# Two-layer block on one core: attention phase with TensorE's program written out, score tiles beside query-major heads, and the values product between the second and third score tile

## The chip, the cores and the metric

One core of a Trainium2 chip runs the whole program in one launch. The metric is the device time of one execution in microseconds; the time before is the median of three runs. A core has five engines with a queue each: TensorE (PE; PEld are its weight loads), VectorE (DVE), ScalarE (ACT), GpSimd (POOL) and SyncE (SP, which issues most of the transfers). They run side by side and wait for each other through semaphores.

## The reference

The program computes two layers: a selective scan with a mixture of experts, and then attention with ALiBi bias beside a second mixture of experts. Only the attention of the second layer matters here: 4 sequences of 1024 tokens, 16 heads of 16 columns.

```python
qkv = (x @ Wqkv + bqkv).reshape(B, L, 3, n_heads, head_dim)
q, k, v = (qkv[:, :, 0], qkv[:, :, 1], qkv[:, :, 2])
scores = jnp.einsum('bqhd,bkhd->bhqk', q, k) / math.sqrt(head_dim)
bias = -jnp.abs(pos[None, :] - pos[:, None]).astype(jnp.float32)
scores = scores + slopes[None, :, None, None] * bias[None, None]
probs = jax.nn.softmax(scores, axis=-1)
out = jnp.einsum('bhqk,bkhd->bqhd', probs, v).reshape(B, L, D)
return out @ Wout + bout
```

## The kernel before, in words

The function `attention` works on 32 pairs of heads (`PAIRS`), one after the other; `p` counts them and `s = p % 4` is the ring slot of their operands. The two heads of a pair lie on the two halves of TensorE's rows: head 0 on rows 0 to 63, head 1 on rows 64 to 127. Their matmuls use separate row groups of the array, so two of them can run side by side.

Each score is computed twice. **Query-major** units (`first`, lines 1308 to 1325, matmuls of lines 1317 and 1323) put 128 queries on the partitions and 512 keys on the columns, for both heads of the pair at once, into PSUM banks 0 and 1 (key half 0) or 2 and 3 (key half 1). VectorE takes the row maximum of both banks with one reduction (`maximum`, line 1431) and frees the banks (`s1_read`). There are 16 units in a pair: 8 query blocks, two halves each. When the 16th is reduced, VectorE closes the maxima with four small operations (lines 1435 to 1443), and SP sends them by eight small transfers into the operand `q_stack` of the pair (line 1219). **Key-major** units (`second`, lines 1332 to 1348, matmuls of lines 1340 and 1346) put 128 keys on the partitions and 512 queries on the columns and subtract the maximum by way of two more operand rows. Key block `kb` (0 to 7) has four such tiles, c0 to c3: c0 and c1 are heads 0 and 1 of query half 0, c2 and c3 those of half 1. They go round three PSUM banks (`SCORE_BANKS`); a tile may be written when the exponential of the tile three places back has read its bank (`score_free`; at a pair's start the places are 2, 1 and 3). ScalarE takes the exponential of each tile (line 1405) into `prob`. The **values product** (`values`, line 1359) multiplies the four tiles of a key block with the values matrix and sums over the key blocks in bank 6; it is a column-tiled product over all 128 rows, eight matmul instructions long. After the last key block of a pair VectorE copies bank 6 out (line 1469), and the next pair's first values product waits for that copy (`o_read`).

In either kind a unit on the diagonal consists of up to two pieces (keys on one side and on the other) and two small bf16 products for the 128 x 128 diagonal block; any other unit is one matmul of 512 columns for each head. Query-major units of key half 0 have the diagonal for query blocks 0 to 3, those of half 1 for 4 to 7; key-major units likewise by their key block.

TensorE's order is written out by hand. The query-major work runs ahead of the key-major work: beside key block `kb` of pair `p` stand two query-major units of `ahead(kb)`: units 8 to 15 of pair p+1 beside blocks 0 to 3, units 0 to 7 of pair p+2 beside blocks 4 to 7. `scores` issues, for a key block, c0 and c1 together (piece by piece, head 0 then head 1), then both query-major units, then c2 and c3 together; `values` of the block before follows. `over_pairs` (line 1174 has the branch) runs 28 pairs in a hardware loop of seven rounds with four pairs each, with semaphore targets in registers, and the last four pairs written out with constants. ScalarE, VectorE, POOL and SP use the same helper. VectorE's own order in a key block is the two maxima of that block; behind block 7 come two additions of expert rows (lines 1421 and 1425), then the maxima of block 0 of the next pair, then the copy of bank 6.

Of the kernel before, what the change touches and what calls it, by code (L numbers as in the profile page):

```python
# [7 lines left out]
F22 = mybir.dt.float32r  # L8
# [4 lines left out]
P = 128  # L13
# [121 lines left out]
def reusable(i):  # L135

    return i + 1
# [977 lines left out]
FIRST_ROWS = PART_ROWS + BIAS_ROWS  # L1115
STACK = FIRST_ROWS + MAX_ROWS
ROW_TILE = P // 2
# [3 lines left out]
QT = SEQ // P  # L1121
PAIRS = BATCH * HEADS // 2
RING = 4
# [5 lines left out]
SCORE_BANKS = (4, 5, 7)  # L1129
# [3 lines left out]
def attention(nc, signals, X, v, q_dram, k_dram, bias_dram, o_dram, s_dram, route, y_dram, w, const):  # L1133

    UNITS = 2 * QT
    SCORES = 4 * QT
    with phase(nc, signals) as stack:
        m = stack.memory
        qs = [m.sb(f"q_stack{s}", [P, SEQ]) for s in range(RING)]
        ks = [m.sb(f"k_stack{s}", [P, 2, SEQ]) for s in range(RING)]  # L1140
        tri_k = [m.sb(f"tri_by_key{s}", [P, 2, P], BF16) for s in range(RING)]
# [142 lines left out]
        def first_ranges(qb, half):  # L1284

            lo, hi, cut = half * 512, half * 512 + 512, P * (qb + 1)
            out = []
            if lo < min(cut, hi):
                out.append((0, lo, min(cut, hi)))
            if max(cut, lo) < hi:  # L1290
                out.append((1, max(cut, lo), hi))
            return out

        def second_ranges(kb, half):

            lo, hi, cut = half * 512, half * 512 + 512, kb * P
            out = []
            if max(cut, lo) < hi:
                out.append((0, max(cut, lo), hi))
            if lo < min(cut, hi):  # L1300
                out.append((1, lo, min(cut, hi)))
            return out

        @block.tensor
        def _(pe):
            T = nc.tensor
            pe.wait_ge(tables_loaded, TABLES)
            pe.sem_inc(pv_done, 2)

            def first(p, s, u):  # L1310

                qb, half = u // 2, u % 2
                pe.wait_ge(s1_read, reusable(p * UNITS + u))
                for n, (side, a, b) in enumerate(first_ranges(qb, half)):
                    for h in range(2):
                        tile = head_rows(h, 0, FIRST_ROWS)
                        last = T.matmul(ps[:, 2 * half + h, a - half * 512:b - half * 512], qs[s][tile, qb * P:(qb + 1) * P].bitcast(F22),  # L1317
                                        ks[s][tile, side, a:b].bitcast(F22), start=n == 0, stop=True, skip_group_check=True)
                if half == qb // 4:
                    for part_no in range(2):  # L1320
                        for h in range(2):
                            tile = head_rows(h, 0, ROW_TILE)
                            last = T.matmul(ps[:, 2 * half + h, qb % 4 * P:qb % 4 * P + P], tri_q[tile, part_no, :],  # L1323
                                            tri_k[s][tile, part_no, :], start=False, stop=True, skip_group_check=True)
                last.then_inc(s1_done, 1)
# [6 lines left out]
            def second(p, s, kb, half):  # L1332

                u = (kb * 2 + half) * 2
                banks = [SCORE_BANKS[(u + h) % 3] for h in range(2)]
                pe.wait_ge(exp_ready, score_free(p, u + 1))
                for n, (side, a, b) in enumerate(second_ranges(kb, half)):
                    for h in range(2):
                        tile = head_rows(h)
                        last = T.matmul(ps[:, banks[h], a - half * 512:b - half * 512], ks[s][tile, side, kb * P:(kb + 1) * P].bitcast(F22),  # L1340
                                        qs[s][tile, a:b].bitcast(F22), start=n == 0, stop=True, skip_group_check=True)
                if half == kb // 4:
                    for part_no in range(2):
                        for h in range(2):
                            tile = head_rows(h, 0, ROW_TILE)
                            last = T.matmul(ps[:, banks[h], kb % 4 * P:kb % 4 * P + P], tri_k[s][tile, part_no, :],  # L1346
                                            tri_q[tile, part_no, :], start=False, stop=True, skip_group_check=True)
                last.then_inc(s2_done, 1)

            def values(p, s, kb):  # L1350
                n = p * QT + kb
                pe.wait_ge(exp_ready, n * 4 + 4 + EXP_BASE)
                if kb == 0:
                    pe.wait_ge(v_ready, p + 1)
                    pe.wait_ge(o_read, p + 1)
                for half in range(2):
                    for h in range(2):
                        c = 2 * half + h
                        last = T.matmul(ps[32 * c:32 * c + 32, 6, :], vs[s % 2][:, h, kb, :], prob[kb % 2][:, c, :],  # L1359
                                        start=(kb == 0), stop=(kb == QT - 1))  # L1360
                last.then_inc(pv_done, 1)

            def scores(p, s, turn, kb, more):

                if kb == 0:
                    pe.wait_ge(max_loaded[s % 2], (p // 2) * MAX_LOADS + MAX_LOADS)
                second(p, s, kb, 0)
                for d, u in ahead(kb, more):
                    slot = (s + d) % RING
                    if u == 0:  # L1370
                        pe.wait_ge(stack_loaded[slot], (turn + (s + d) // RING) * STACK_LOADS + STACK_LOADS)
                    first(p + d, slot, u)
                second(p, s, kb, 1)

            def body(p, s, turn, more=2):

                for kb in range(1, QT):
                    scores(p, s, turn, kb, more)
                    values(p, s, kb - 1)
                if more:  # L1380
                    scores(p + 1, (s + 1) % RING, turn + (s + 1) // RING, 0, 2 if more == 2 and not isinstance(p, int) else more - 1)
                values(p, s, QT - 1)

            pe.wait_ge(stack_loaded[0], STACK_LOADS)
            for u in range(UNITS):
                first(0, 0, u)
            pe.wait_ge(stack_loaded[1], STACK_LOADS)
            for u in range(LEAD):
                first(1, 1, u)
            scores(0, 0, 0, 0, 2)  # L1390
            over_pairs(pe, body)

        @block.scalar
        def _(act):
            act.sem_inc(exp_ready, EXP_BASE)

            def body(p, s, turn, more=2):
                for kb in range(QT):
                    for c in range(4):
                        u = kb * 4 + c  # L1400
                        if c % 2 == 0:
# [555 lines left out]
```

## Time and profile before

| | |
|---|---|
| median of 3 runs | 2045.06 us (2044.1 to 2046.74) |
| the profiled execution | 2039.67 us |
| its span, first to last instruction | 2037.9 us |
| mean granted TensorE clock | 0.939 |
| busy: PE, DVE, ACT, POOL | 1706.5, 1163.8, 855.2, 318.5 us |

The page cuts the span into 40 slices; each digit is a busy share in tenths, and `PEclk` is the granted clock in tenths. Attention fills the slices from about the 24th to the 39th. Matmuls are pipelined and the profile models their ends, so a matmul's duration includes its latency, and a busy matmul unit is not one at its peak: the distance between the starts of two matmuls says more than the duration of one.

### The profile page before, as it was taken

How to read it: one execution, taken by the hardware profiler on the slowest of the kernel's cores; microseconds unless marked ns; L12 is line 12 of the kernel's file. 1: busy time of each engine (PE TensorE's matmuls, PEld its weight loads, DVE VectorE, ACT ScalarE, POOL GpSimd, SP SyncE). 2: the span in 40 equal slices, each digit the busy share in tenths (PEclk: the TensorE clock that was granted, in tenths of full speed). 3: DMA queues.
4: the chain of work that ended last, by engine and by line, in shares of the span. 5: the costliest groups of instructions: out<-in, count | busy, mean ns of one | idle time of the engine just before them, and what ended most of it. 6: DMA issues, size and time to landing. Idle time of an engine off the chain costs nothing. (4 is left out here: it accounts for less than half of the span.)

```text
span 2037.9 us, 37778 instructions
## 1 busy us (share of the span) xinstructions
PE 1706.5 (84%) x11472; PEld 1043.7 (51%) x11473; DVE 1163.8 (57%) x1727; ACT 855.2 (42%) x1616; POOL 318.5 (16%) x512
## 2 busy tenths in 40 slices
PE   4449899999997996919699379999999999999946
PEld 3426466666665786804599334444444444444415
DVE  4641222222222676564455279898889898888813
ACT  2212122222222332403344037676767676777740
POOL 0031112211222342000450101111111111111100
PEclk9999899999998998959799669999999999999988
DMA  4152011111112121227444334344444344444116
GB/s 149 41 187 75 30 45 46 45 45 44 46 45 76 42 64 48 82 57 289 162 139 141 74 54 71 71 83 72 83 73 76 72 71 71 77 72 85 31 56 212
DMA packets 108948, 168.24 MB, mean 83 GB/s; under 512 B 22852, under 2 KB 69956, under 8 KB 108460
## 3 DMA queue, kind: packets, MB, share of 16 engines
q1 hardware_dynamic: 98284, 137.87, 26.0%
q0 software_dynamic: 10560, 28.85, 6.3%
q8 instruction: 81, 1.33, 0.3%
q14 instruction: 23, 0.19, 0.0%
HBM read 119.59 MB, written 46.55 MB: 82 GB/s over the span
## 5 line engine op out<-in xcount | busy, mean ns | idle before, releaser
L1405 ACT ACTIVATE prob<-ps_attn 128x512 f32<-128x512 f32 x1024 | 555.9, 595 | 282.7 <-PE ps_attn L1346 209.9
L1431 DVE TENSOR_REDUCE top<-ps_attn 128x2 f32<-128x1024 f32 x512 | 602.3, 1219 | 119.3 <-PE ps_attn L1323 64.7
L1340 PE MATMUL ps_attn<-q_stack,k_stack 54*128 54x512 f32 (+3 forms) x1408 | 264.8, 417 | 50.1 <-issue 14.6
L1340 PEld LDWEIGHTS ps_attn<-q_stack,k_stack 54*128 54x128 f32 x1408 | 120.5, 189 | 327.7 <-ACT prob L1405 303.6
L1359 PE MATMUL ps_attn<-prob,v_stage 128*32 128x512 f32 x2048 | 279.0, 617 | 0.2 <-ACT prob L1405 0.2
L1317 PE MATMUL ps_attn<-k_stack,q_stack 52*128 52x512 f32 (+3 forms) x1408 | 219.8, 390 | 42.5 <-DMA tri_by_key<-in_tri_by_key 33.3
L999 DVE TENSOR_TENSOR hidden<-silu,ps_routed 128x512 f32<-128x512 f32 x72 | 49.5, 687 | 214.7 <-PE ps_routed L927 214.7
L1317 PEld LDWEIGHTS ps_attn<-k_stack,q_stack 52*128 52x128 f32 x1408 | 131.0, 198 | 67.7 <-DMA tri_by_key<-in_tri_by_key 29.0
L927 PE MATMUL ps_routed<-wg,rows_t 128*128 x288 | 137.5, 600 | 1.2 <-ACT rows_t L966 0.7
L936 PE MATMUL ps_routed<-wd,hidden_t 128*128 x576 | 136.2, 379 | 1.0 <-DVE hidden_t L1004 1.0
L927 PE MATMUL ps_routed<-wu,rows_t 128*128 x288 | 136.3, 596 | 0.0
L936 PEld LDWEIGHTS ps_routed<-wd,hidden_t 128*128 128x128 f32 x576 | 109.5, 190 | 46.2 <-issue 35.2
L1258 POOL COPY v_stage<-v 128x128 f32 (+1 forms) x64 | 16.8, 288 | 661.6 <-PE ps_attn L1359 660.8
L1004 DVE COPY hidden_t<-ps_routed 128x512 f32<-128x512 f32 x72 | 49.8, 691 | 116.2 <-PE ps_routed L918 116.2
L976 ACT COPY y_rows<-ps_routed 128x256 f32<-128x256 f32 x72 | 26.8, 373 | 208.0 <-PE ps_routed L936 208.0
L971 ACT ACTIVATE silu<-ps_routed 128x512 f32<-128x512 f32 x72 | 43.0, 597 | 120.4 <-PE ps_routed L927 120.4
L927 PEld LDWEIGHTS ps_routed<-wu,rows_t 128*128 128x128 f32 x288 | 55.3, 192 | 70.0 <-issue 70.0
L895 POOL DMA_INDIRECT rows<-xn_rows_dram,row_tokens x72 | 70.1, 973 | 58.3 <-POOL row_tokens L892 58.3
L1323 PE MATMUL ps_attn<-tri_by_key,tri_by_query 64*128 64x128 bf16 x1024 | 77.2, 231 | 0.0
L1346 PE MATMUL ps_attn<-tri_by_query,tri_by_key 64*128 64x128 bf16 x1024 | 75.1, 225 | 0.0
L288 PE MATMUL ps_route<-ident,xn_stage 128*128 128x128 f32 x128 | 34.3, 369 | 48.7 <-DVE xn_stage L392 48.3
L927 PEld LDWEIGHTS ps_routed<-wg,rows_t 128*128 128x128 f32 x288 | 49.6, 192 | 36.8 <-issue 36.8
(220 smaller groups left out, 2484.4 us busy)
## 6 DMA issues: line engine op xcount, KB each, us to landing
k_stack<-k_dram SPq DMA_DIRECT2D x192, 128.0 KB
y_rows_dram<-y_rows SPq DMA_DIRECT2D x72, 128.0 KB, 1.7
xn_rows_dram<-xn_stage SPq DMA_DIRECT2D x64, 128.0 KB, 1.7
wi_raw<-in_wi SPq DMA_DIRECT2D x8, 1024.0 KB, 5.4
wo_raw<-in_wo SPq DMA_DIRECT2D x8, 1024.0 KB, 7.8
q_dram<-qk_part SPq DMA_DIRECT2D x16, 512.0 KB, 4.1
k_dram<-qk_part SPq DMA_DIRECT2D x16, 512.0 KB, 4.8
q_stack<-q_dram SPq DMA_DIRECT2D x64, 128.0 KB
```

The lines of the kernel that those rows point to most:

```text
L895: nc.gpsimd.indirect_dma_start(xg[s][:], None, xn_dram, bass.IndirectOffsetOnAxis(ap=ids[s][:, 0:1], axis=0)).then_inc(gathered[s], 16)
L927: last = nc.tensor.matmul(ps[:, bank, :], xt[s][:, k, :], wt[:, bass.ds(e, 1), k, :], start=(k == 0), stop=(k == HC - 1))
L936: last = nc.tensor.matmul(ps_y, ht[s][:, c, :], wd[:, bass.ds(e, 1), c, :], start=(c == 0), stop=(c == IC - 1))
L999: nc.vector.tensor_tensor(h[s][:], sg[s][:], ps[:, 2 + s, :], ALU.mult).then_inc(h_ready, 1)
L1004: nc.vector.tensor_copy(ht[s][:], ps_ht[s]).then_inc(ht_ready, 1)
L1317: last = T.matmul(ps[:, 2 * half + h, a - half * 512:b - half * 512], qs[s][tile, qb * P:(qb + 1) * P].bitcast(F22), ks[s][tile, side, a:b ...
L1323: last = T.matmul(ps[:, 2 * half + h, qb % 4 * P:qb % 4 * P + P], tri_q[tile, part_no, :], tri_k[s][tile, part_no, :], start=False, stop=T ...
L1340: last = T.matmul(ps[:, banks[h], a - half * 512:b - half * 512], ks[s][tile, side, kb * P:(kb + 1) * P].bitcast(F22), qs[s][tile, a:b].bi ...
L1346: last = T.matmul(ps[:, banks[h], kb % 4 * P:kb % 4 * P + P], tri_k[s][tile, part_no, :], tri_q[tile, part_no, :], start=False, stop=True, ...
L1359: last = T.matmul(ps[32 * c:32 * c + 32, 6, :], vs[s % 2][:, h, kb, :], prob[kb % 2][:, c, :], start=(kb == 0), stop=(kb == QT - 1))
L1405: nc.scalar.activation(prob[kb % 2][:, c, :], ps[:, SCORE_BANKS[u % 3], :], ACT.Exp, scale=UNIT[c % 2]).then_inc(exp_ready, 1)
L1431: V.reduce_max(top[:, half, :, qb], ps[:, 2 * half:2 * half + 2, :], AX.X).then_inc(s1_read, 1)
```

## The change

TensorE's part of `attention` no longer uses `over_pairs`: the 32 pairs are written out, with constants as semaphore targets. `first` and `second` are cut into single matmuls: `key_major(p, u, step)` is one matmul of one score tile, `query_major(p, u, h, step)` one matmul of one head of a query-major unit. `scores` now does half a key block: for each of its two tiles it issues the tile's steps in turn with the steps of the other head of one query-major unit (c0 beside head 1, c1 beside head 0). Each half does one of the two query-major units. `values` of the block before is issued between the two halves, where it stood behind the second. Each tile signals ScalarE by itself, and ScalarE waits for each; a tile waits for its own bank only. The other engines' programs are as before.

```diff
+            def query_major(p, u, h, step):
...
+                if h == 0 and step == (3 if diagonal else len(ranges) - 1):
+                    mm.then_inc(s1_done, 1)
...
+            def key_major(p, u, step):
...
+                if step == (3 if diagonal else len(ranges) - 1):
+                    mm.then_inc(s2_done, 1)
...
-                second(p, s, kb, 0)
-                for d, u in ahead(kb, more):
-                    slot = (s + d) % RING
+                units = ahead(kb, more)
+                if units:
+                    d, u = units[half]
                     if u == 0:
-                        pe.wait_ge(stack_loaded[slot], (turn + (s + d) // RING) * STACK_LOADS + STACK_LOADS)
-                    first(p + d, slot, u)
-                second(p, s, kb, 1)
...
+                        pe.wait_ge(stack_loaded[(p + d) % RING], ((p + d) // RING + 1) * STACK_LOADS)
+                    pe.wait_ge(s1_read, reusable((p + d) * UNITS + u))
+                for h in range(2):
+                    c = kb * 4 + half * 2 + h
+                    pe.wait_ge(exp_ready, score_free(p, c))
+                    for step in range(4):
+                        key_major(p, c, step)
+                        if units:
+                            query_major(p + d, u, 1 - h, step)
...
-            scores(0, 0, 0, 0, 2)
-            over_pairs(pe, body)
+            for p in range(PAIRS):
+                s, more = p % RING, PAIRS - 1 - p
+                for kb in range(QT):
+                    scores(p, s, kb, more, 0)
+                    if kb > 0:
+                        values(p, s, kb - 1)
+                    elif p > 0:
+                        values(p - 1, (p - 1) % RING, QT - 1)
+                    scores(p, s, kb, more, 1)
+            values(PAIRS - 1, (PAIRS - 1) % RING, QT - 1)
...
-                        if c % 2 == 0:
-                            act.wait_ge(s2_done, (p * SCORES + u) // 2 + 1)
+                        act.wait_ge(s2_done, p * SCORES + u + 1)
```

## Rows read from the trace of the kernel before

**Rows 1.** The page: span, and TensorE and its clock in 40 slices.
```profile
span 2037.9 us, 37778 instructions
...
PE   4449899999997996919699379999999999999946
...
PEclk9999899999998998959799669999999999999988
```

**Rows 2.** Stretches: length, busy us (instructions) of PE, PEld, DVE, ACT, POOL, clock, DMA, GB/s.
```profile
1200.00:1940.00 740.00, 689.87 (x6604) 313.61 (x6604) 630.79 (x700) 533.23 (x983) 81.58 (x180) 0.98 0.40 71
```

**Rows 3.** Waits from 1200 to 1940: who, for whom, total us, times, longest.
```profile
PEld ps_attn L1340 <- ACT prob L1405: 289.0, 469, 1.7
...
PE ps_attn L1340 <- issue: 14.6, 6, 2.7
...
PE ps_attn L1340 <- DMA q_stack<-neg_top_t: 3.7, 8, 0.7
```

**Rows 4.** Instructions on `ps_attn`: durations ns min/median/max, first and last start.
```profile
L1405 ACT ACTIVATE prob<-ps_attn x1024: 589/596/600, 1192.8 to 1962.8; 128x512 f32<-128x512 f32 x171
```

**Rows 5.** Timeline (start, us, what, count, idle before), VectorE, where a pair's maxima close.
```profile
1475.84 0.18 DVE L1435 TENSOR_TENSOR topmost<-top 128x16 f32<-128x16 f32 x1
...
1502.90 0.18 DVE L1435 TENSOR_TENSOR topmost<-top 128x16 f32<-128x16 f32 x1
...
1525.91 0.17 DVE L1435 TENSOR_TENSOR topmost<-top 128x16 f32<-128x16 f32 x1
...
1885.27 0.17 DVE L1435 TENSOR_TENSOR topmost<-top 128x16 f32<-128x16 f32 x1
```

**Rows 6.** Timeline, TensorE's first matmul behind its loop's branch.
```profile
1492.53 0.50 PE L1340 MATMUL ps_attn<-q_stack,k_stack 54*128 54x384 f32 x4 [2.68 <-issue]
```

**Rows 7.** Timeline of one key block in the written-out tail, TensorE and ScalarE.
```profile
1907.20 0.50 PE L1340 MATMUL ps_attn<-q_stack,k_stack 54*128 54x512 f32 x2
...
1907.54 0.45 PE L1317 MATMUL ps_attn<-k_stack,q_stack 52*128 52x128 f32 x4
1907.74 1.09 ACT L1405 ACTIVATE prob<-ps_attn 128x512 f32<-128x512 f32 x2 [0.34 <-PE ps_attn L1340]
...
1907.93 0.47 PE L1317 MATMUL ps_attn<-k_stack,q_stack 52*128 52x512 f32 x2
...
1908.39 0.50 PE L1340 MATMUL ps_attn<-q_stack,k_stack 54*128 54x512 f32 x2
...
1908.95 1.07 PE L1359 MATMUL ps_attn<-prob,v_stage 128*32 128x512 f32 x8
1909.07 1.09 ACT L1405 ACTIVATE prob<-ps_attn 128x512 f32<-128x512 f32 x2 [0.24 <-PE ps_attn L1346]
1909.95 0.19 PEld L1340 LDWEIGHTS ps_attn<-q_stack,k_stack 54*128 54x128 f32 x2 [0.84 <-ACT prob L1405]
```

**Rows 8.** Timeline of the tail, VectorE's maxima, closing and copy, and what follows.
```profile
1893.59 0.29 PE L1323 MATMUL ps_attn<-tri_by_key,tri_by_query 64*128 64x128 bf16 x4
...
1893.92 2.35 DVE L1431 TENSOR_REDUCE top<-ps_attn 128x2 f32<-128x1024 f32 x2 [0.39 <-PE ps_attn L1323]
...
1899.44 0.68 DVE L1469 COPY o_stage<-ps_attn 128x512 f32<-128x512 f32 x1
...
1900.66 1.06 PE L1359 MATMUL ps_attn<-prob,v_stage 128*32 128x512 f32 x8
...
1906.55 1.22 DVE L1431 TENSOR_REDUCE top<-ps_attn 128x2 f32<-128x1024 f32 x1
1907.80 0.18 DVE L1435 TENSOR_TENSOR topmost<-top 128x16 f32<-128x16 f32 x1
...
1908.64 1.18 DVE L1431 TENSOR_REDUCE top<-ps_attn 128x2 f32<-128x1024 f32 x1
```

**Rows 9.** Timeline of TensorE alone where the two row groups are 0.03 us apart.
```profile
1896.48 0.28 PE L1346 MATMUL ps_attn<-tri_by_query,tri_by_key 64*128 64x128 bf16 x3
1896.57 0.48 PE L1317 MATMUL ps_attn<-k_stack,q_stack 52*128 52x512 f32 x1
1896.58 0.22 PE L1346 MATMUL ps_attn<-tri_by_query,tri_by_key 64*128 64x128 bf16 x1
```

More of the change, by code:

```diff
@@ L1308, in _ @@
             pe.sem_inc(pv_done, 2)
[L1310 to L1325, printed above, removed]
+            def query_major(p, u, h, step):
+                s, qb, half = p % RING, u // 2, u % 2
+                bank = ps[:, 2 * half + h, :]
+                ranges, diagonal = first_ranges(qb, half), half == qb // 4
+                if step < len(ranges):
+                    side, a, b = ranges[step]
+                    tile = head_rows(h, 0, FIRST_ROWS)
+                    mm = T.matmul(bank[:, a - half * 512:b - half * 512], qs[s][tile, qb * P:(qb + 1) * P].bitcast(F22),
+                                  ks[s][tile, side, a:b].bitcast(F22), start=step == 0, stop=True, skip_group_check=True)
+                elif diagonal and step >= 2:
+                    tile = head_rows(h, 0, ROW_TILE)
+                    mm = T.matmul(bank[:, qb % 4 * P:qb % 4 * P + P], tri_q[tile, step - 2, :], tri_k[s][tile, step - 2, :],
+                                  start=False, stop=True, skip_group_check=True)
+                if h == 0 and step == (3 if diagonal else len(ranges) - 1):
+                    mm.then_inc(s1_done, 1)
             def score_free(p, u):
@@ L1330, in score_free @@
                 return p * SCORES + before + 1 + EXP_BASE
[L1332 to L1348, printed above, removed]
+            def key_major(p, u, step):
+                s, kb, half, h = p % RING, u // 4, u // 2 % 2, u % 2
+                bank = ps[:, SCORE_BANKS[u % 3], :]
+                ranges, diagonal = second_ranges(kb, half), half == kb // 4
+                if step < len(ranges):
+                    side, a, b = ranges[step]
+                    tile = head_rows(h)
+                    mm = T.matmul(bank[:, a - half * 512:b - half * 512], ks[s][tile, side, kb * P:(kb + 1) * P].bitcast(F22),
+                                  qs[s][tile, a:b].bitcast(F22), start=step == 0, stop=True, skip_group_check=True)
+                elif diagonal and step >= 2:
+                    tile = head_rows(h, 0, ROW_TILE)
+                    mm = T.matmul(bank[:, kb % 4 * P:kb % 4 * P + P], tri_k[s][tile, step - 2, :], tri_q[tile, step - 2, :],
+                                  start=False, stop=True, skip_group_check=True)
+                if step == (3 if diagonal else len(ranges) - 1):
+                    mm.then_inc(s2_done, 1)
@@ L1350, in values, with first @@
+            def first(p, u):
+                pe.wait_ge(s1_read, reusable(p * UNITS + u))
+                for step in range(4):
+                    query_major(p, u, 1, step)
+                    query_major(p, u, 0, step)
             def values(p, s, kb):
@@ L1361, in values, with scores @@
                 last.then_inc(pv_done, 1)
-            def scores(p, s, turn, kb, more):
-                if kb == 0:
+            def scores(p, s, kb, more, half):
+                if kb == 0 and half == 0:
                     pe.wait_ge(max_loaded[s % 2], (p // 2) * MAX_LOADS + MAX_LOADS)
-                second(p, s, kb, 0)
-                for d, u in ahead(kb, more):
-                    slot = (s + d) % RING
+                units = ahead(kb, more)
+                if units:
+                    d, u = units[half]
@@ L1370, in scores @@
                     if u == 0:
-                        pe.wait_ge(stack_loaded[slot], (turn + (s + d) // RING) * STACK_LOADS + STACK_LOADS)
-                    first(p + d, slot, u)
-                second(p, s, kb, 1)
[L1375 to L1382, printed above, removed]
+                        pe.wait_ge(stack_loaded[(p + d) % RING], ((p + d) // RING + 1) * STACK_LOADS)
@@ L1384, in _ @@
+                    pe.wait_ge(s1_read, reusable((p + d) * UNITS + u))
+                for h in range(2):
+                    c = kb * 4 + half * 2 + h
+                    pe.wait_ge(exp_ready, score_free(p, c))
+                    for step in range(4):
+                        key_major(p, c, step)
+                        if units:
+                            query_major(p + d, u, 1 - h, step)
             pe.wait_ge(stack_loaded[0], STACK_LOADS)
             for u in range(UNITS):
-                first(0, 0, u)
+                first(0, u)
@@ L1387, in _ @@
             pe.wait_ge(stack_loaded[1], STACK_LOADS)
             for u in range(LEAD):
-                first(1, 1, u)
-            scores(0, 0, 0, 0, 2)
-            over_pairs(pe, body)
+                first(1, u)
+            for p in range(PAIRS):
[7 more added lines that the diff above has]
+                    scores(p, s, kb, more, 1)
```

## Prediction

> **What bounds the kernel now.** I read the page first: TensorE is busy nearly throughout the last half of the span and its clock is at full rate there [rows 1]. The change touches only the attention phase, so I went to the stretch view for that phase: VectorE is busy 631 of 740 us, ScalarE 533, TensorE 690 at a clock of 0.98 [rows 2]. A busy TensorE is not one at its peak, so the waits come next: its weight loads wait 289 us for ScalarE's exponentials, 469 times, and six times its matmuls wait over 2 us for "issue" [rows 3]. The exponentials run from 1192.8 to 1962.8 us [rows 4]: 770 us for 32 pairs of heads. That is the time at stake; the rest of the program is not touched.
>
> How long is one pair? The VectorE operation that closes a pair's maxima marks it. Ordinary pairs in the loop: 1502.90 to 1525.91, 23.01 us. Over TensorE's back edge: 1475.84 to 1502.90, 27.06. In the straight-line tail, pairs 28 to 31: 1885.27 to 1907.80, 22.53 [rows 5, 8]. So the tail already shows today's order without a loop.
>
> What sets 22.53 is a chain, which the tail's timeline shows for one key block [rows 7]: first score pair issued 1907.20, its exponential starts 1907.74 (0.54 later), the second pair may start when that tile is read, 1908.39 (0.65), the values product follows at 1908.95 (0.56), the next block's first pair at 1909.95 (1.00). Sum 2.75. Both query-major units lie inside the 1.19 us between the two score pairs and cost nothing. All three engines wait a little in each block.
>
> **The change, part 1: no loop on TensorE.** The back edge costs 2.68 us of idle matmul unit in the row shown [rows 6], and the pair around it is 4.05 us longer than an ordinary one [rows 5]; it occurs six times [rows 3], so 6 x 4.05 = 24.3 us go. Constants in place of registers make an ordinary pair a tail pair at best: 23.01 - 22.53 = 0.48 us, for the 27 pairs after pair 0 that run in the loop, 13.0 us. ScalarE and VectorE keep their loops, so between 0 and 13.0 of this goes; I take all of it, since in the new order the first exponential of a block, the one that waits for two semaphores, leaves the chain (next part). Sum: **-37.3 us**. The straight-line program is about four times as long; its feed costs nothing visible in the tail's four pairs, and I take nothing.
>
> **Part 2: the chain of one block in the new order.** Now TensorE does first slot pair (c0, c1), values product of the block before, second slot pair (c2, c3); each score tile stands beside one query-major head. c1 of the next block needs the bank of c2 (three banks, three tiles back). So the chain is: c2 issued right behind the values product, exponential of c2, c1 of the next block, values product, c2 again. Its links are those of [rows 7]: 0.54 to the exponential when c2 is a plain 512 columns (key blocks 0 to 3), 0.68 when it carries the diagonal (1908.39 to 1909.07, key blocks 4 to 7); 0.65 to the release of c1; then c1 with the diagonal, or beside it a query-major head with the diagonal, and the switch to the values product, 0.56; values 1.00. That is 0.54 + 0.65 + 0.56 + 1.00 = **2.75** for blocks 0 to 3 and **2.89** for 4 to 7. The finer hand-over (one signal per tile) gains nothing: the old chain ran from the first pair over the second, the new one from the second over the first, with the same links.
>
> **Part 3: what was covered and loses its cover.** Between two values products there is now one block's worth of query-major work, split by the values product, and three things come out on the path.
>
> (a) Pair boundary. The bank order jumps there: c0 waits for c30 and c1 for c31. 0.68 to the exponential of c30, 0.49 more to that of c31 (the pitch of two exponentials: 1.09 us for two of 0.60 [rows 7]), 0.65, 0.56, 1.00: **3.38**.
>
> (b) The copy of the output bank. VectorE's program has it behind the two maxima of block 0 of the next pair, and the next pair's first values product waits for it. Before, the copy ended at 1900.12 and that product started at 1900.66 [rows 8]: covered by 0.5 us. After, the second of those maxima belongs to a query-major unit that is issued only behind the values product: 1.00 for that product; the unit's head 0 stands on the row group of c2, so 0.34 for c2 from idle (1907.20 to 1907.54) and 0.39 for two pieces and the diagonal (1907.54 to 1907.93) [rows 7]; about 0.20 to VectorE's start (first diagonal matmul at 1893.59, maximum at 1893.92, less 0.13 of streaming); 1.13 for the maximum (two take 2.35, one 1.22); 0.68 for the copy and 0.03 to TensorE [rows 8]. Sum: 1.00 + 0.93 + 1.13 + 0.71 = **3.77** instead of 2.75.
>
> (c) The closing of the maxima. The last unit of a pair lies in the second slot pair of block 3, so: 1.00, again 0.93 to its maximum, 2.09 to the start of the next maximum (1906.55 to 1908.64), 1.25 until that one's banks are free [rows 8], then 0.34 + 0.39 for the first slot pair that waited for them and 0.08 for the switch: 6.08 for two blocks, from the values product of block 2 to that of block 4, instead of about 5.6.
>
> One pair: 2.75 + 2.75 + 6.08 + 2.89 + 2.89 + 3.38 + 3.77 = **24.51 us**, against 22.53 in today's tail: +1.98. It counts fully for pairs 1 to 29, 57.4 us. Pairs 0 and 30 have one half of it each (no copy, or no units two pairs ahead), +2.0; pair 31 has no query-major work, +0. Together +59.4, less 37.3: **+22 us**. SP's queue is not touched, nor is the order in it: the transfers of the maxima, for which a pair's first key-major unit waits, cost TensorE 3.7 us in all today, at most 0.7 once [rows 3]; a longer pair gives them more room, so I take nothing. POOL's staging of the values matrix waits for a values product of the pair before, early in a pair; that stays.
>
> Unknown: how row groups behave when the two matmuls side by side differ in length, since today both heads always do the same. Bounds from the nearest rows. Wholly independent: the sum above. In program order: a query-major head 0 may not start before c1 or c3 does. For that the row at 1896.57 speaks against: a query-major matmul starts 0.01 us before the last key-major one of the other row group that stands ahead of it in the program [rows 9]. Price, if it holds: head 0 starts behind the other head's 0.39 instead of c2's 0.26 (two thirds of 0.39 for 512 of 768 columns) plus its own issue, about 0.2 later in (b), 0.2 in (c), 0.1 in another block, 0.5 a pair: +16 us over 30 pairs. The Trainium skill has this rule ("TensorE: Matmul & The Clock Gate", Part 3, The mechanism): matmuls start and end strictly in program order, across row groups too. By it the sum would be that second one; the row is thin evidence against it.
>
> **The rivals.**
> 1. Program order between row groups: 2045.1 + 22 + 16 = 2083.
> 2. Unequal neighbours do not overlap at all. Each slot pair then takes about 0.4 us more (two times 512 columns, 0.26 each, no longer beside the 768), 0.8 a block, some 6 a pair, 200 us: about 2240. Equal neighbours plainly overlap [rows 7], so this is unlikely.
> 3. Faster: the two VectorE stalls (b) and (c) do not appear, because the units of the second slot pair reach VectorE early enough for the copy and the closing to end ahead of TensorE. It decides from (b): VectorE would have to end the copy 1.0 us sooner. Then a pair is 24.51 - 1.02 - 0.48 = 23.0, +0.48 for 29 pairs, +14 less 37: -23, so 2022. For it: VectorE has 740 - 631 us of idle time [rows 2]. Against: its order is fixed and the second maximum cannot start before its unit.
> 4. Loop gain and stalls cancel, one of (b) and (c) half hidden: 2045.
> 5. The straight-line program starves TensorE now and then, or ScalarE's added register work on each wait lands on c2 (0.08 x 8 x 28 = 18 us): about 2086.
>
> **How the numbers follow.** The profiled execution took 2039.67 us (span 2037.9), 5.4 below the median of the runs shown, 2045.06; +22 gives 2061.7 for a run like it and **2067** on the median. Forecast 0.42; rival 1 0.20; rival 2 0.06; rival 3 0.17; rival 4 0.06; rival 5 0.09. The range 2020 to 2100 takes in rivals 1, 3, 4, 5 and leaves out 2 and the far sides. About 0.2%, 4 us, is what a measurement of this kernel can tell from no change: faster 0.18, same 0.06, slower 0.76.
>
> **What would show it.** The six long "issue" waits gone and every pair alike (part 1). Values products 2.75 to 2.9 us apart in most blocks (part 2); one gap of about 3.8 behind the output copy, with TensorE's values product waiting for VectorE's copy, and one pair of blocks of about 6.1 behind the closing of the maxima (part 3). A query-major head 0 starting well ahead of c1 or c3 would settle rival 1. I am wrong if the values product after the copy does not wait, or if blocks come at 2.5 us: then c2's exponential is not the chain.

## The result, and the profile after

The changed kernel takes 2091.84 us (median of 4 runs, 2084.89 to 2104.36) against 2045.9 us (4 runs, 2044.1 to 2047.4): a ratio of 1.023 (1.017 to 1.029). The forecast was 2067. The profiled execution took 2085.59 us, 45.9 more than the profiled one of before; the forecast for that pair of executions was +22.

The page of the changed kernel: span, and TensorE and its granted clock in 40 slices. It answers to [rows 1].

```profile
span 2083.8 us, 37532 instructions
...
PE   4449899999997996556997589998999999989946
...
PEclk9999999999998998878999589999999999999988
```

The view of the instructions on `ps_attn` (number, durations in ns as minimum, median and maximum, first and last start) gives the length of the stretch at stake. It answers to [rows 4].

```profile
L1415 ACT ACTIVATE prob<-ps_attn x1024: 591/597/620, 1193.3 to 2008.4; 128x512 f32<-128x512 f32 x171
```

From the first start to the last that is 815.1 us where it was 770.0: 45.1 of the 45.9 us are in the attention phase, as they should be. An exponential takes as long as it did. This length, called the stretch from here on, is what I compare in the experiments, since the phases ahead of it move by some us from execution to execution (the first exponential starts between 1193 and 1202 us).

Next the waits of the values product (line 1365) from 1200 to 1960: who, for whom, total us, times, longest.

```profile
PE ps_attn L1365 <- ACT prob L1415: 27.2, 27, 1.0
...
PE ps_attn L1365 <- DVE o_stage L1479: 2.1, 2, 1.1
```

That product waits 29 times for about 1 us; before, no row of the waits had it. It waits for several semaphores, and the view names ScalarE 27 times; but the exponentials concerned are long done, and what ends just ahead of it each time is VectorE's copy of bank 6 (line 1479, below). The six long "issue" waits of [rows 3] are gone, and so are the waits for the transfers of the maxima.

**Pairs.** VectorE's closing of the maxima marks them, as in [rows 5].

```profile
1494.17 0.18 DVE L1445 TENSOR_TENSOR topmost<-top 128x16 f32<-128x16 f32 x1
...
1519.09 0.18 DVE L1445 TENSOR_TENSOR topmost<-top 128x16 f32<-128x16 f32 x1
...
1545.34 0.17 DVE L1445 TENSOR_TENSOR topmost<-top 128x16 f32<-128x16 f32 x1
```

24.92 us and 26.25 us: there are two kinds of pair. 18 of the 30 pairs behind a wait for the copy (pairs 1 to 30) are of the first kind and 12 of the second. From the values product of one block to that of the next, the first kind runs 2.74, 2.79, 2.79, 3.42, 2.87, 2.87, 3.40 and 4.03 us.

**An ordinary block** (start, us, what, count, idle before), TensorE and ScalarE:

```profile
1499.99 1.06 PE L1365 MATMUL ps_attn<-prob,v_stage 128*32 128x512 f32 x8
...
1500.99 0.38 PE L1340 MATMUL ps_attn<-q_stack,k_stack 54*128 54x256 f32 x1
...
1501.65 2.06 ACT L1415 ACTIVATE prob<-ps_attn 128x512 f32<-128x512 f32 x4 [0.81 <-PE ps_attn L1344]
...
1502.30 0.50 PE L1340 MATMUL ps_attn<-q_stack,k_stack 54*128 54x512 f32 x1
...
1502.87 1.06 PE L1365 MATMUL ps_attn<-prob,v_stage 128*32 128x512 f32 x8
```

The chain is the one of the prediction: 1.00 for the product, 0.66 to the exponential of c2, 0.65 until c1 of the next block may have its bank, 0.57 to the next product; 2.88.

**The block with the copy**, timeline of TensorE and VectorE:

```profile
1506.26 1.06 PE L1365 MATMUL ps_attn<-prob,v_stage 128*32 128x512 f32 x8
...
1507.10 2.45 DVE L1441 TENSOR_REDUCE top<-ps_attn 128x2 f32<-128x1024 f32 x2
1507.26 0.49 PE L1340 MATMUL ps_attn<-q_stack,k_stack 54*128 54x512 f32 x1
1507.26 0.78 PE L1318 MATMUL ps_attn<-k_stack,q_stack 52*128 52x128 f32 x4
...
1507.66 0.28 PE L1322 MATMUL ps_attn<-tri_by_key,tri_by_query 64*128 64x128 bf16 x2
1507.75 0.48 PE L1340 MATMUL ps_attn<-q_stack,k_stack 54*128 54x512 f32 x1
...
1507.88 0.28 PE L1322 MATMUL ps_attn<-tri_by_key,tri_by_query 64*128 64x128 bf16 x2
...
1509.47 0.68 DVE L1479 COPY o_stage<-ps_attn 128x512 f32<-128x512 f32 x1
...
1510.30 1.07 PE L1365 MATMUL ps_attn<-prob,v_stage 128*32 128x512 f32 x8 [1.00 <-ACT prob L1415]
```

The product streams for 1.00 us, then c2 and the query-major unit beside it begin, the second of the two maxima starts at 1508.33 (the two take 2.45 together, one 1.23, so it starts 1.22 behind 1507.10), the copy at 1509.47, and TensorE stands idle for 1.00 us until the copy is through. In [rows 8] the copy was ahead of that product by 0.5 us.

**The blocks with the closing of the maxima**, timeline of TensorE and VectorE:

```profile
1515.83 1.07 PE L1365 MATMUL ps_attn<-prob,v_stage 128*32 128x512 f32 x8
...
1517.83 1.23 DVE L1441 TENSOR_REDUCE top<-ps_attn 128x2 f32<-128x1024 f32 x1 [0.43 <-PE ps_attn L1322]
...
1519.93 3.51 DVE L1441 TENSOR_REDUCE top<-ps_attn 128x2 f32<-128x1024 f32 x3
1521.20 0.50 PE L1340 MATMUL ps_attn<-q_stack,k_stack 54*128 54x512 f32 x1 [0.67 <-DVE top L1441]
...
1522.04 1.06 PE L1365 MATMUL ps_attn<-prob,v_stage 128*32 128x512 f32 x8
```

Two blocks in 6.21 us: 2.00 to the last maximum of the pair, 2.10 with the closing to the next maximum, 1.27 until its banks are free, 0.84 to the product.

**The second kind of pair** begins behind the same wait. Timeline one pair earlier, TensorE and VectorE:

```profile
1483.22 0.68 DVE L1479 COPY o_stage<-ps_attn 128x512 f32<-128x512 f32 x1
...
1484.04 1.65 PE L1365 MATMUL ps_attn<-prob,v_stage 128*32 128x512 f32 x8 [1.01 <-ACT prob L1415]
...
1485.62 0.79 PE L1340 MATMUL ps_attn<-q_stack,k_stack 54*128 54x512 f32 x1
...
1486.22 0.43 PE L1322 MATMUL ps_attn<-tri_by_key,tri_by_query 64*128 64x128 bf16 x2
...
1488.11 1.07 PE L1365 MATMUL ps_attn<-prob,v_stage 128*32 128x512 f32 x8
```

The stretch view for the block behind the wait, in a pair of the second kind and in one of the first (length, busy us and instructions of PE, PEld, DVE, ACT, POOL, granted clock, DMA share, GB/s):

```profile
1484.00:1487.40 3.40, 3.36 (x21) 1.95 (x22) 1.15 (x2) 0.77 (x2) 1.28 (x2) 0.56 1.05 151
1510.30:1513.70 3.40, 3.40 (x36) 1.78 (x36) 2.38 (x3) 1.87 (x4) 0.99 (x2) 1.00 1.11 149
```

A wait of 1.01 us, and TensorE then runs at its lower level of 1.2 GHz for nearly all of this stretch (0.56 granted): the product takes 1.65 instead of 1.07, and the block 4.07 instead of 2.74. In the other pair the wait is 1.00 us and the clock stays at 2.4 GHz. Counted in order of time, the 12 waits with the lower clock behind them are every second one from the 1st to the 15th and from the 24th to the 30th; the eight from the 16th to the 23rd have none.

### The profile page after: what moved, and what is told of

It reads as the page before. It is cut to its first block and busy times, and to the rows that moved or that the text cites. A ratio compares the mean times of both kernels' runs of the same rounds, so it can differ in the third digit from the quotient of the medians.

```text
span 2083.8 us, 37532 instructions
## 1 busy us (share of the span) xinstructions
PE 1729.5 (83%) x11472; PEld 1119.4 (54%) x11473; DVE 1170.7 (56%) x1727; ACT 840.7 (40%) x1616; POOL 321.1 (15%) x512
## 5 line engine op out<-in xcount | busy, mean ns | idle before, releaser
L1441 DVE TENSOR_REDUCE top<-ps_attn 128x2 f32<-128x1024 f32 x512 | 609.4, 1221 | 158.7 <-PE ps_attn L1322 106.4
L1415 ACT ACTIVATE prob<-ps_attn 128x512 f32<-128x512 f32 x1024 | 541.6, 599 | 343.0 <-PE ps_attn L1344 194.5
L1340 PE MATMUL ps_attn<-q_stack,k_stack 54*128 54x512 f32 (+3 forms) x1408 | 434.2, 401 | 47.4 <-ACT prob L1415 19.3
L1318 PE MATMUL ps_attn<-k_stack,q_stack 52*128 52x512 f32 (+3 forms) x1408 | 443.1, 412 | 35.8 <-DMA tri_by_key<-in_tri_by_key 29.0
L1340 PEld LDWEIGHTS ps_attn<-q_stack,k_stack 54*128 54x128 f32 x1408 | 222.1, 193 | 309.4 <-DVE top L1441 225.8
L1365 PE MATMUL ps_attn<-prob,v_stage 128*32 128x512 f32 x2048 | 283.3, 626 | 31.6 <-ACT prob L1415 28.3
L1318 PEld LDWEIGHTS ps_attn<-k_stack,q_stack 52*128 52x128 f32 x1408 | 231.1, 198 | 44.5 <-DMA tri_by_key<-in_tri_by_key 29.2
L1322 PE MATMUL ps_attn<-tri_by_key,tri_by_query 64*128 64x128 bf16 x1024 | 142.5, 232 | 0.0
L1344 PE MATMUL ps_attn<-tri_by_query,tri_by_key 64*128 64x128 bf16 x1024 | 138.2, 225 | 0.0
L1258 POOL COPY v_stage<-v 128x128 f32 (+1 forms) x64 | 16.8, 288 | 703.1 <-PE ps_attn L1365 702.3
L1365 PEld LDWEIGHTS ps_attn<-prob,v_stage 128*32 128x32 f32 x2048 | 41.3, 108 | 65.4 <-ACT prob L1415 41.2
```

The source lines that it names most:

```text
L1318: mm = T.matmul(bank[:, a - half * 512:b - half * 512], qs[s][tile, qb * P:(qb + 1) * P].bitcast(F22), ks[s][tile, side, a:b].bitcast(F22) ...
L1322: mm = T.matmul(bank[:, qb % 4 * P:qb % 4 * P + P], tri_q[tile, step - 2, :], tri_k[s][tile, step - 2, :], start=False, stop=True, skip_gr ...
L1340: mm = T.matmul(bank[:, a - half * 512:b - half * 512], ks[s][tile, side, kb * P:(kb + 1) * P].bitcast(F22), qs[s][tile, a:b].bitcast(F22) ...
L1344: mm = T.matmul(bank[:, kb % 4 * P:kb % 4 * P + P], tri_k[s][tile, step - 2, :], tri_q[tile, step - 2, :], start=False, stop=True, skip_gr ...
L1441: V.reduce_max(top[:, half, :, qb], ps[:, 2 * half:2 * half + 2, :], AX.X).then_inc(s1_read, 1)
```

## The experiments

The theory was: +45 us are the two stalls of VectorE's order (copy and closing) and the half clock behind the first of them, plus the longer pair boundary, less the back edges. The rivals were: the order of matmuls in TensorE's queue (a query-major head that has to stand behind c1 or c3), the finer signals, and the length of the straight-line program.

**e1_written_out: the old order without TensorE's loop.** The kernel before, with one edit:

```diff
-            over_pairs(pe, body)
+            for p in range(PAIRS):
+                body(p, p % RING, p // RING, PAIRS - 1 - p)
```

> The kernel before, with TensorE's 32 pairs written out and nothing else changed. If all of the 0.48 us by which a pair in the loop exceeds a pair in the tail is TensorE's own register work: every pair 22.5 us, 37 us less than before, about 2008. If that 0.48 us is ScalarE's register work on the first exponential of each block (0.08 us, eight blocks), which stays in a loop here: pairs of 23.0 us, only the six back edges go, 24 us less, about 2021. If the straight-line program is fed badly: no gain.

Measured: 2016.51 us (2014.0 to 2019.56) against 2044.89 us, ratio 0.985 (0.983 to 0.987). The exponentials, in the view of the instructions on `ps_attn`:

```profile
L1406 ACT ACTIVATE prob<-ps_attn x1024: 590/596/599, 1196.4 to 1941.6; 128x512 f32<-128x512 f32 x171
```

The stretch is 745.2 us, 24.8 less than before, which is the six back edges at the 4.05 us of [rows 5]. The ordinary pair stays at 23.06 us: constants on TensorE give nothing. So the straight-line program costs nothing, and the 0.48 us a pair between loop and tail belong to another engine.

**e1b_act_too: the same, with ScalarE written out as well.**

```diff
-            over_pairs(pe, body)
+            for p in range(PAIRS):
+                body(p, p % RING, p // RING, PAIRS - 1 - p)
...
-            over_pairs(act, body)
+            for p in range(PAIRS):
+                body(p, p % RING, p // RING)
```

> As e1_written_out, with ScalarE's attention program written out too. Pairs of 22.5 us and about 2008 by either reading; if it is 13 us below e1_written_out, the 0.48 us a pair was ScalarE's, if it is equal, TensorE's.

Measured: 2010.08 us (2007.67 to 2017.27), ratio 0.982 (0.980 to 0.984).

```profile
L1406 ACT ACTIVATE prob<-ps_attn x1024: 588/596/600, 1201.9 to 1938.7; 128x512 f32<-128x512 f32 x171
```

The stretch is 736.8 us, 8.4 less than with e1, and a block of the loop part falls from 2.83 to 2.75 us, the tail's length. ScalarE's register work ahead of its two-semaphore wait, the one at c0, is what costs 0.08 us a block in the old order: from the signal of c0 to its exponential the trace has 0.10 us with e1 and 0.02 with e1b, and at c2, where ScalarE waits for one semaphore, 0.02 with both. Not all of 8 x 0.08 us a pair arrives, because another wait comes up at the pair boundary (waits from 1200 to 1930, who, for whom, total, times, longest):

```profile
PEld ps_attn L1340 <- DMA q_stack<-neg_top_t: 39.6, 28, 1.9
```

In [rows 3] this transfer was waited for 3.7 us by the matmuls (a weight load waited for it once, 1.2 us); the weight loads here stand ahead of the matmuls. At some 22.7 us a pair it lengthens 18 of the loop's 27 boundaries (gaps of 3.16 to 3.81 us; the others have 3.08 to 3.13).

**e3_copy_first: the changed kernel, with the copy between the two maxima.** Only VectorE's program is edited:

```diff
-                if more:
-                    maxima(p + 1, (s + 1) % RING, 0, 2 if more == 2 and not isinstance(p, int) else more - 1)
+                left = 2 if more == 2 and not isinstance(p, int) else more - 1
+                units = ahead(0, left) if more else []
+                for d, u in units[:1]:
+                    maximum(p + 1 + d, u)
...
+                for d, u in units[1:]:
+                    maximum(p + 1 + d, u)
```

> The changed kernel with VectorE's copy of the output bank put between the two maxima of block 0, where it no longer waits for the second of them. The gap behind the last values product of a pair falls from 4.03 us to about 2.9, and the 1.0 us wait of the values product goes: 30 us less. If the stretches at half clock (1.33 us in 12 pairs of the profile) come from that wait, they go too, 16 us more: about 2040. If the clock falls because of the pair boundary, they stay: about 2055.

Measured: 2045.37 us (10 runs, 2043.1 to 2059.56), ratio to the kernel before 1.001 (0.999 to 1.003). The exponentials, then a pair's first block on VectorE, then the waits of the values product:

```profile
L1415 ACT ACTIVATE prob<-ps_attn x1024: 590/597/617, 1198.7 to 1970.7; 128x512 f32<-128x512 f32 x171
```

```profile
1495.86 1.22 DVE L1441 TENSOR_REDUCE top<-ps_attn 128x2 f32<-128x1024 f32 x1
1496.99 0.68 DVE L1481 COPY o_stage<-ps_attn 128x512 f32<-128x512 f32 x1
1497.59 3.63 DVE L1441 TENSOR_REDUCE top<-ps_attn 128x2 f32<-128x1024 f32 x3
```

```profile
PEld ps_attn L1365 <- issue: 10.0, 63, 0.3
PEld ps_attn L1365 <- ACT prob L1415: 0.6, 3, 0.3
```

The copy now stands right behind the first maximum, the product never waits for it, its gap falls from 4.03 to 2.95 us, and every pair is of one kind (23.97). The stretch is 772.0 us: 43.1 less than the changed kernel. From the pairs alone it would be 30 x 0.95 = 28.5 for the wait and 12 x 1.33 = 16.0 for the half clock, 44.5. One operation's place in VectorE's order is thus worth nearly as much as the whole change costs.

**e4_close_late: e3, and the closing of the maxima one maximum later.** Two buffers `top`, and the four closing operations come behind the first maximum of block 4:

```diff
-                    maximum(p + d, u)
-                    if (d, u) == (1, UNITS - 1):
-                        negate(p + 1)
+                    maximum(p + d, u, (s + d) % 2)
+                    if (d, u) == ((1, UNITS - 1) if more < 2 else (2, 0)):
+                        negate(p + 1, (s + 1) % 2)
```

> e3_copy_first with VectorE's closing of a pair's maxima (four small operations) moved behind the first maximum of block 4, on a second buffer for the row maxima. If the two blocks from the values product of block 2 to that of block 4 are long because the closing delays that maximum: 6.21 us fall to about 5.7, pairs from 23.97 to 23.4 us, 16 us less than e3_copy_first, about 2029. If they are long because the unit itself comes late: unchanged, 2045. The maxima's transfers start 1.2 us later, which may cost at the pair boundary.

Measured: 2027.79 us (2025.66 to 2031.96), ratio 0.991 (0.989 to 0.993).

```profile
L1415 ACT ACTIVATE prob<-ps_attn x1024: 592/597/621, 1193.3 to 1948.5; 128x512 f32<-128x512 f32 x171
```

The stretch is 755.2 us, 16.8 less than with e3; the gap behind block 3 falls from 3.42 to 2.87 and the others stay: 30 x 0.55 = 16.5. That is stall (c), alone.

**e2_values_last: the changed kernel, with the values product behind both halves again.**

```diff
+                    scores(p, s, kb, more, 1)
...
-                    scores(p, s, kb, more, 1)
```

> The changed kernel with the values product put back behind the fourth tile; the tiles still stand beside query-major heads. If the place of the values product costs the time (it separates the second query-major unit from VectorE, so that copy and closing come late): pairs of 22.6 to 23.1 us, no wait for the copy, 2010 to 2025. If it is the unequal neighbours on the two row groups that cost: pairs stay near 24.5 us, 2070 or more.

Measured: 2021.66 us (2019.27 to 2024.08), ratio 0.988 (0.986 to 0.990).

```profile
L1415 ACT ACTIVATE prob<-ps_attn x1024: 591/599/620, 1197.1 to 1944.5; 128x512 f32<-128x512 f32 x171
```

The stretch is 747.4 us, 67.7 less than the changed kernel, and the pair 23.22. Key-major and query-major matmuls still stand side by side here; so the place of the product makes the change slow. The mixed neighbours have a small share: e5, below, has the same signals and the product last but does not mix, and its stretch is 10.7 us shorter (736.7).

**e5_tile_signals: the old order, without a loop, with one wait and one signal for each tile.** It takes `key_major` and `query_major` of the changed kernel and its wait on ScalarE, in the order of before (c0 and c1 whole, both query-major units, c2 and c3, product):

```diff
+            def tiles(p, kb, half):
+                for h in range(2):
+                    pe.wait_ge(exp_ready, score_free(p, kb * 4 + half * 2 + h))
+                    for step in range(4):
+                        key_major(p, kb * 4 + half * 2 + h, step)
...
-                        if c % 2 == 0:
-                            act.wait_ge(s2_done, (p * SCORES + u) // 2 + 1)
+                        act.wait_ge(s2_done, p * SCORES + u + 1)
```

> The order of before (first two tiles, both query-major units, last two tiles, values product), TensorE written out, with the change's one signal and one wait for each tile. If the finer hand-over gains nothing, as the chain says: pairs of 23.06 us as in e1_written_out, about 2016. If it lets the second tile of each pair start its exponential or its writing earlier on the chain: 5 to 15 us less.

Measured: 2010.09 us (2008.76 to 2011.88), ratio 0.981 (0.980 to 0.983).

```profile
L1413 ACT ACTIVATE prob<-ps_attn x1024: 590/597/621, 1194.6 to 1931.3; 128x512 f32<-128x512 f32 x171
```

The stretch is 736.7 us, 8.5 less than with e1, which differs from it by the signals and waits (and by the first tile of each two standing whole ahead of the second). The pair falls from 23.06 to 22.77, nearly all of it in one gap, the one at the pair boundary: 3.17 to 2.91 (medians). There c0 and c1 wait for the exponentials of the last two tiles of the pair before. First such a boundary of e1, then one of e5, ScalarE and TensorE; the values product ahead of it starts at 1480.99 and 1475.84:

```profile
1481.10 1.08 ACT L1406 ACTIVATE prob<-ps_attn 128x512 f32<-128x512 f32 x2 [0.29 <-PE ps_attn L1346]
...
1482.33 0.50 PE L1340 MATMUL ps_attn<-q_stack,k_stack 54*128 54x512 f32 x2 [0.28 <-ACT prob L1406]
```

```profile
1475.58 1.09 ACT L1413 ACTIVATE prob<-ps_attn 128x512 f32<-128x512 f32 x2
...
1476.85 0.51 PE L1340 MATMUL ps_attn<-q_stack,k_stack 54*128 54x512 f32 x2
```

With e1 the two exponentials end 1.19 us behind the start of that product, and c0 and c1 start together, at 1.34, after an idle time of 0.28. With e5 they end at 0.83, and c0 and c1 start at 1.01, without a wait. So it is the exponentials that moved: with a signal for each tile, and the first tile whole ahead of the second, they need no longer wait until both tiles are written. The transfers of the maxima are waited for here too:

```profile
PEld ps_attn L1340 <- DMA q_stack<-neg_top_t: 27.3, 27, 1.4
```

**e8_tiles_act: e5 with ScalarE written out** (the edit of e1b on ScalarE).

> e5_tile_signals with ScalarE's program written out too, that is, the order of before without any loop on these two engines and with one signal a tile. By the chain the same as e1b_act_too, about 2010, bounded by the maxima's transfers at the pair boundary; if tile signals help at the boundary (the first tile no longer waits for the exponential of the last), some 5 us less.

Measured: 2007.89 us (2004.59 to 2009.41), ratio 0.980 (0.978 to 0.982), the fastest of all here; its interval overlaps that of e5. Most gaps fall (the plain blocks to 2.74), by 0.40 us a pair in all against e5, but the pair only to 22.68: on average the pair boundary, where the same transfers are waited for, takes 0.19 back and the gap behind block 3 another 0.16 (3.03 instead of 2.87; why is not shown).

```profile
PEld ps_attn L1340 <- DMA q_stack<-neg_top_t: 33.9, 27, 1.9
```

**e6_query_ahead: the changed kernel, with the four steps of query head 0 ahead of c1 and c3** in TensorE's program:

```diff
+                    for step in range(4 if units and h == 1 else 0):
+                        query_major(p + d, u, 0, step)
...
-                        if units:
-                            query_major(p + d, u, 1 - h, step)
+                        if units and h == 0:
+                            query_major(p + d, u, 1, step)
```

> The changed kernel with the four steps of query-major head 0 issued ahead of the second tile of each half (c1, c3) instead of between its steps. If row groups run independently but their ends are signalled in the order of the program, the maximum of a unit that now waits for c3's end starts about 0.12 us earlier behind the pair's last values product (1.08 us from the half's first weight load to about 0.95) and behind block 3: pairs of about 24.7 us instead of 24.92. If a matmul may not start ahead of one that stands before it on the other row group, c3 and c1 start later and pairs get longer. If neither order counts, nothing changes.

Measured in one run only: 2070.87 us, beside 2047.89 for the kernel before. The block with the copy, TensorE and VectorE:

```profile
1503.74 1.06 PE L1365 MATMUL ps_attn<-prob,v_stage 128*32 128x512 f32 x8
...
1504.57 2.35 DVE L1443 TENSOR_REDUCE top<-ps_attn 128x2 f32<-128x1024 f32 x2
...
1505.37 0.28 PE L1322 MATMUL ps_attn<-tri_by_key,tri_by_query 64*128 64x128 bf16 x2
...
1506.83 0.68 DVE L1481 COPY o_stage<-ps_attn 128x512 f32<-128x512 f32 x1
...
1507.66 1.06 PE L1365 MATMUL ps_attn<-prob,v_stage 128*32 128x512 f32 x8 [0.90 <-ACT prob L1417]
```

The two maxima now follow each other without a gap (2.35 together; in the changed kernel 2.45), the copy starts 3.09 behind the product where it was 3.21, and the gaps of (c) and (b) are 3.32 and 3.93 instead of 3.42 and 4.03: 24.72 a pair. So a head's place in the program is worth 0.2 us a pair. All its pairs are of the first kind: behind 28 waits of 0.90 to 0.91 us, and two of 1.00 and 1.01 at the end, no block ran at the lower clock in this execution. Its stretch is 793.9 us, 21.2 less than the changed kernel's, of which 30 x 0.20 = 6 are the head's place; the half clock that is missing here is worth 12 x 1.33 = 16.

## Why the prediction was right or wrong

The runs add up to the whole difference, by the stretches: 770.0 before; -24.8 without TensorE's loop (e1); -8.5 with signals by tile (e5); then +78.4 for the order alone, to 815.1. Of the 78.4, 43.1 go with the copy (e3), 16.8 with the closing (e4), and the remaining 18.5 are e4 against e5: 0.63 a pair, of which 0.49 is the pair boundary (3.40 against 2.91) and 0.13 the block of the copy (2.95 against 2.82). Divided the other way, 67.7 of the 78.4 are the place of the product (e2) and 10.7 the mixing. The medians of the runs give the same steps within 4 us.

- **The loop, -37.3.** The back edges' 24.3 were right (24.8 with e1). The 13.0 for registers had the wrong owner: TensorE's constants gain nothing (e1), ScalarE's do (e1b). The conclusion held in the new order all the same, since ScalarE keeps its registers there and a pair of the loop (24.92) is as long as one of the written-out tail (24.90): that work is off the new chain, as the prediction said.
- **The chain of a block, 2.75 and 2.89.** Right: 2.74 to 2.79 and 2.87, link by link in the block shown above.
- **"The finer hand-over gains nothing."** Wrong by 0.29 us a pair in the old order, at the pair boundary (e5). In a block, it is right.
- **(a) Pair boundary, 3.38.** Right: 3.40.
- **(b) Copy, 3.77.** The mechanism was right in each link, and the size was not: 4.03. The second maximum starts 1.07 us behind c2 where I had 0.93, and the product starts 0.15 behind the copy's end (1510.15 to 1510.30) where I had 0.03, which no row of [rows 8] shows.
- **(c) Closing, 6.08.** 6.21. Of the 0.13, 0.07 is the first of these two reasons (the maximum starts 1.00 behind c2); the rest is spread over the other links, the last of which took 0.84 where I had 0.81, with 0.08 for a switch that no row shows. (b) and (c) together, 0.39, and 0.02 from (a) make the pair 24.92 instead of 24.51: 30 x 0.41 = 12 us.
- **The step that failed: a new wait was priced at its own length.** In 12 pairs the wait for the copy is followed by a block at 1.2 GHz, 1.33 us each, 16 us in all. No term of the sum had it. 12 + 16 are 28; from that go 3.5, because the 27 pairs from 1 to 27 took 23.14 us each before, without their back edges counted at 4.05, and not the 23.01 of the row I had chosen, and about 1.5 in pair 0 and at the ends: the 23 between +22 and +45. The trace of before had shown it, and I had read over it. The row of [rows 6] is a TensorE that has stood idle for 2.68 us, and the 3.5 us behind it in the stretch view (columns as above) and the next product in the timeline are:

```profile
1492.50:1496.00 3.50, 3.47 (x28) 1.55 (x28) 2.36 (x2) 2.17 (x4) 1.31 (x2) 0.64 1.03 165
```

```profile
1494.66 1.94 PE L1359 MATMUL ps_attn<-prob,v_stage 128*32 128x512 f32 x8
```

That product takes 1.94 us instead of 1.07, all of it at the lower clock (0.50 granted from 1494.66 to 1496.60). Of the 4.05 us of this back edge, 3.04 lie in the gap with the branch (5.87 instead of 2.83) and 1.02 in the next one (3.85 instead of 2.83). All six back edges of that trace have the lower clock behind them. Taken as one lump, the 4.05 hid that a stall of TensorE has a second price.

- **The range.** It reached up to 2100 because of rivals 1 (2083) and 5 (2086). Neither happened as described, and the lower clock was in none of the rivals; that the measured 2091.84 lies within the range is luck.

**The rivals.** *Program order between row groups* was given 0.5 us a pair (30 x 0.5 is 15, where 16 was added). Its mechanism falls: in the copy's block all four pieces of the query-major unit, head 0's among them (the first at 1507.59), have started before c3 does at 1507.75, though head 0's stand behind c3 in the program. The Trainium skill ("TensorE: Matmul & The Clock Gate", Part 3, The mechanism) says that matmuls start and end strictly in program order; for the starts the trace disagrees, by 0.16 us here. What keeps the order of the program is the signals: the unit's last matmul ends at 1508.17 and c3, ahead of it in the program, at 1508.23; the semaphore records of the trace put c3's signal at 1508.25 and the unit's at 1508.31, and the maximum starts at 1508.33, 0.16 behind its own unit's end, where [rows 8] have 0.04. So it is in all 464 half blocks of pairs 1 to 29: the signal of c1 or c3 and that of the unit beside it come in the order of the program, in 282 of them against the order of the ends that the profile models, and there the signal that is held back comes 0.07 to 0.18 us behind its own matmul's end, the other one 0.01. With that unit ahead of c3 (e6) the maximum starts 0.05 behind the unit's end (1505.65 to 1505.70), although there VectorE itself was busy until then. The effect is 0.10 in (b) and 0.10 in (c). *Unequal neighbours* overlap: a block would else be some 0.8 longer, and it is not. *The hidden stalls* did not happen, nor did half of them (both stand in full), but the place that the rival named decides: e3 and e4 take both stalls away, by VectorE's order instead of TensorE's, and e4 comes out at 2027.79, near the 2022 of that rival. *ScalarE's register work on c2* is refuted by the tail.

**What stays open.** What decides whether a wait for the copy is followed by the lower clock: 12 of 30 were, after 0.99 to 1.12 us, and the others after waits of the same length were not; none was in e6's single run. The pattern in time (every second wait, then none for eight, then every second again) says that it is not the length of the wait alone. A number of such blocks that changes from run to run would fit the spread of the changed kernel's four runs: the two longer ones (2098.09 and 2104.36 us) have granted clocks of 0.927 and 0.926, the two shorter ones (2085.59, 2084.89) 0.936 and 0.937, and 9 and 14 more such blocks at 1.33 us would make the difference; but only the run of 2085.59 us has a trace.

## What to carry to other kernels

Moving a product on one engine moves everything that another engine's fixed order has placed behind the units that now come later; follow the moved unit's consumer to the next operations of that engine, and ask who waits for those (here an output copy, worth 43 us, that could simply go one place earlier). Price a new stall of TensorE from the rows behind an old one as well as from its length, since the block that follows may run at half clock. A difference between loop and tail names no engine: write out one engine at a time before giving it to one.

## What the runs showed of the hardware that I had not expected

- A TensorE that stood idle for no more than 0.67 us at a time otherwise (pairs 1 to 29) fell from 2.4 to 1.2 GHz behind a single wait of 1.0 us, and cost 1.33 us more than the wait; it did so behind 12 of 30 such waits. In the kernel before it did so behind all six idle times of 2.19 to 2.68 us (the back edges) and behind none of the shorter ones between them (from 1235 to 1960 us), of 0.73 us at most.
- Matmuls on separate row groups overtake each other in start (0.16 us), while their signals keep the order of the program (in 464 of 464 half blocks).
- A branch at the end of a loop round costs about 4.1 us on TensorE's path (24.8 us for six, e1), about a quarter of it in the block behind it, at the lower clock. ScalarE's register arithmetic ahead of a wait for two semaphores costs 0.08 us each time where it lies on the chain (e1b), and nothing where it doesn't (the changed kernel).
